# State-space layer: logarithms of the step sizes in PSUM, a sixth pair by seven products, and a new order of calls

### What does this kernel compute?

```python
h = x * rsqrt(mean(x * x) + EPS) * norm_w
gate, hBC, dt = split(einsum('bsd,od->bso', h, in_proj_w))
hid, B, C = split(silu(causal_conv(hBC, conv_w, conv_b)))      # 4 taps
dt = softplus(dt + dt_bias)                                    # 128 heads
A_cs = cumsum(-exp(A_log) * dt, per chunk)
M = einsum('bcihn,bcjhn->bcijh', Ch, Bh) * L                   # L = exp(segsum(A))
Y_diag = einsum('bcijh,bcjhp->bcihp', M, hid * dt)
states = einsum('bclhn,bhcl,bclhp->bchpn', Bh, exp(A_last - A_cs), hid * dt)
Y_off = einsum('bclhn,bchpn,bhcl->bclhp', Ch, prev_states, exp(A_cs))
y = group_rms_norm((Y_diag + Y_off + Dp * hid) * silu(gate)) * gnorm_w
x = layernorm(x + x + einsum('bsd,od->bso', y, out_proj_w))
x = layernorm(x + ffn(x))                                      # int32 weights with scales
```

### Which lines change?

`FAST` goes from 6 to 5: tiles 10 and 11 become a pair by seven products. The PSUM banks of the ordinary tiles swap, so that the pairs go on from them, and the step sizes' projection takes the other bank with them. The logarithms `ln_t` leave SBUF: ScalarE writes them to `turn_bank`, VectorE subtracts in place there and adds from there. All calls between head and tail stand in a new order on all five engines; the work that they do is otherwise the same. The core of the diff (reordered calls are shown for the start of TensorE's and GpSimd's lists alone):

```diff
-FAST = 6
+FAST = 5
...
     if k < 2 * FAST:
-        return k % 2
-    return (k // 2 - FAST + 1 + k % 2) % 2
+        return (k + FAST) % 2
+    return (k // 2 + 1 + k % 2) % 2
...
         u_t = sb("u_t", [P, TOKENS], F32, steps)
-        ln_t = sb("ln_t", [P, TOKENS], F32, steps)
...
-                nc.scalar.activation(dt_t[:, part], proj[1][:, part], ACT.Identity, bias=dt_bias_col).then_inc(sp_act, 1)
+                nc.scalar.activation(dt_t[:, part], proj[1 - bank_of(0)][:, part], ACT.Identity, bias=dt_bias_col).then_inc(sp_act, 1)
...
                     act.wait_ge(sp_dve, hf + 1)
-                    nc.scalar.activation(ln_t[:, part], u_t[:, part], ACT.Ln).then_inc(sp_act, 1)
+                    nc.scalar.activation(turn_bank[hf][:, :], u_t[:, part], ACT.Ln).then_inc(sp_act, 1)
...
                     act.wait_ge(sp_act, 8 + hf)
                     act.wait_ge(sp_dve, 3 + hf)
-                    nc.scalar.activation(u_t[:, part], ln_t[:, part], ACT.Exp, scale=-1.0).then_inc(sp_act, 1)
+                    nc.scalar.activation(u_t[:, part], turn_bank[hf][:, :], ACT.Exp, scale=-1.0).then_inc(sp_act, 1)
...
                 dve.wait_ge(sp_pool, hf + 1)
-                nc.vector.tensor_tensor(ln_t[:, part], ln_t[:, part], e_t[:, part], ALU.subtract).then_inc(sp_dve, 1)
+                nc.vector.tensor_tensor(turn_bank[hf][:, :], turn_bank[hf][:, :], e_t[:, part], ALU.subtract).then_inc(sp_dve, 1)
             for hf, part in enumerate(halves):
                 dve.wait_ge(sp_dve, 5 + hf)
-                nc.vector.scalar_tensor_tensor(dt_t[:, part], dt_t[:, part], 0.0, ln_t[:, part], ALU.max, ALU.add)\
+                nc.vector.scalar_tensor_tensor(dt_t[:, part], dt_t[:, part], 0.0, turn_bank[hf][:, :], ALU.max, ALU.add)\
...
                 tok = slice(hf * HALF, (hf + 1) * HALF)
-                three_passes(proj[1][:, tok], [lambda t: dtw_hi_part[:, t * P:t * P + P], lambda t: dtw_lo_part[:, t * P:t * P + P]],
+                three_passes(proj[1 - bank_of(0)][:, tok], [lambda t: dtw_hi_part[:, t * P:t * P + P], lambda t: dtw_lo_part[:, t * P:t * P + P]],
...
@@ GpSimd
-            split_lo(3)
             split_out_lo(0)
             gate_lo(0)
+            gate_lo(1)
+            split_lo(3)
             token_sums(0)
-            gate_lo(1)
             split_lo(4)
+            split_lo(5)
             suffix_sums()
-            split_lo(5)
             gate_lo(2)
             gate_lo(3)
+            token_sums(1)
             split_out_lo(1)
+            token_sums(2)
+            token_sums(3)
+            split_lo(6)
+            token_sums(4)
+            hidden_lo(0)
+            token_sums(5)
+            token_sums(6)
             split_out_lo(2)
-            for n in range(1, 5):
-                token_sums(n)
-            split_lo(6)
+            token_sums(7)
             split_lo(7)
-            hidden_lo(0)
+            token_sums(8)
             hidden_lo(1)
-            token_sums(5)
             hidden_lo(2)
-            token_sums(6)
             after_mixes(0)
-            gate_lo(4)
             split_lo(8)
             hidden_lo(3)
-            split_out_lo(3)
             split_lo(9)
-            split_lo(10)
-            token_sums(7)
+            token_lo(0)
+
+            combine(5)
+            gated(0)
+            gate_lo(4)
             gate_lo(5)
-            token_sums(8)
-            gated(0)
-            hidden_lo(4)
-            hidden_lo(5)
-            token_lo(0)
             token_lo(1)
             gate_lo(6)
             gate_lo(7)
-            split_lo(11)
-
-            combine(6)
+            hidden_lo(4)
+            hidden_lo(5)
+            quarters_lo_a(5)
+            split_out_lo(3)
+            quarters_lo_b(5)
             token_lo(2)
             hidden_lo(6)
+            token_lo(3)
+
+            combine(6)
             after_mixes(1)
-            gate_lo(8)
+            hidden_lo(7)
             quarters_lo_a(6)
             quarters_lo_b(6)
-            hidden_lo(7)
-            token_lo(3)
+            split_out_lo(4)
+            gate_lo(8)
 
             combine(7)
-            split_out_lo(4)
-            gate_lo(9)
...
@@ TensorE
+            turn(1)
             project(4, 0)
-            turn(1)
+            turn(2)
             project(4, 1)
-            turn(2)
             project(5, 0)
+            project(5, 1)
             turn(3)
-            project(5, 1)
             project(6, 0)
             project(6, 1)
+            project(7, 0)
             turn(4)
-            project(7, 0)
             project(7, 1)
-            turn(5)
             prefix(0)
             within_chunk(0)
+            turn(5)
             prefix(1)
+            project(8, 0)
             turn(6)
-            project(8, 0)
+            project_c(1)
+            turn_y(0)
             project(8, 1)
-            project_c(1)
             project(9, 0)
             project(9, 1)
-            project(10, 0)
-            project(10, 1)
-            turn_y(0)
+            project_gate(1)
             turn(7)
-            project_gate(1)
             prefix(2)
-            project(11, 0)
+            out_proj(0)
             turn(8)
-            project(11, 1)
-            out_proj(0)
+
+            product_1(5)
+            product_2(5)
+            product_3(5)
+            product_4(5)
+            product_5(5)
+            product_6(5)
+            product_7(5)
             within_chunk(1)
+            prefix(3)
+            turn(9)
 
             product_1(6)
-            turn(9)
-            prefix(3)
             product_2(6)
+            product_3(6)
             turn(10)
-            product_3(6)
             product_4(6)
-            turn(11)
             product_5(6)
             turn_y(1)
+            turn(11)
             product_6(6)
             product_7(6)
             project_gate(2)
...
```

More of the change, by code:

```diff
@@ L522, in _ @@
             load_tile(6)
-            load_tile(7)
             load_cs(0)
             load_cs(1)
+            load_tile(7)
+            load_tile(8)
             load_gate(1)
-            for n in range(8, 12):
+            for n in range(9, 12):
                 load_tile(n)
@@ L539, in _ @@
             load_gate(3)
-            load_cs(3)
-            load_tile(18)
-            load_tile(19)
             load_out(2)
+            for n in range(18, 22):
+                load_tile(n)
+            load_gate(4)
             load_cs(4)
+            load_tile(22)
             load_c(3)
[L546 to L550, removed]
+            for n in range(23, 26):
+                load_tile(n)
             load_cs(5)
-            load_tile(24)
-            load_tile(25)
             load_out(3)
@@ L558, in _ @@
             load_out(4)
-            load_cs(6)
-            for n in range(28, 31):
+            for n in range(28, 32):
                 load_tile(n)
             load_gate(6)
-            load_tile(31)
+            load_out(5)
+            load_tile(32)
+            load_cs(6)
+            load_tile(33)
             load_c(4)
-            load_out(5)
-            for n in range(32, 36):
-                load_tile(n)
+            load_tile(34)
+            load_tile(35)
             load_gate(7)
             load_out(6)
+            load_tile(36)
+            load_tile(37)
             load_cs(7)
-            for n in range(36, 40):
-                load_tile(n)
[L573 to L579, removed]
+            load_cs(8)
+            load_c(5)
+            load_tile(38)
+            load_tile(39)
+            load_gate(8)
+            for n in range(40, 44):
+                load_tile(n)
             load_out(7)
@@ L583, in _ @@
             load_gate(9)
+            load_out(8)
+            load_tile(46)
+            load_tile(47)
             load_cs(9)
-            load_out(8)
-            for n in range(46, 50):
-                load_tile(n)
             load_cs(10)
+            load_c(6)
+            load_tile(48)
+            load_tile(49)
             load_gate(10)
-            load_c(6)
             load_out(9)
@@ L598, in _ @@
             load_out(10)
-            load_tile(54)
-            load_tile(55)
-            load_cs(12)
[L602 to L607, removed]
+            for n in range(54, 58):
+                load_tile(n)
+            load_gate(12)
+            load_tile(58)
+            load_tile(59)
+            load_c(7)
+            load_cs(12)
+            load_tile(60)
+            load_tile(61)
             load_out(11)
@@ L618, in _ @@
             load_out(13)
-            for n in range(68, 72):
+            for n in range(68, 71):
                 load_tile(n)
+            load_cs(15)
+            load_tile(71)
             load_gate(15)
-            load_cs(15)
             load_out(14)
@@ L866, in _ @@
             quarters_lo_b(8)
+            for n in range(12, 15):
+                gate_lo(n)
+            combine(9)
             hidden_lo(10)
             hidden_lo(11)
```

(222 more changed lines are left out.)

904 lines of the change are left out of this document (437 added, 467 removed).

### Where does the old version spend its time?

One profiled execution on the slowest core, in us unless ns is written; L12 is line 12 of the kernel. 1 busy time (PEld: TensorE's weight loads), 2 busy tenths in 40 slices (PEclk: granted clock), 3 DMA queues, 4 the chain that ended last, 5 costly groups with the idle time before them and its releaser, 6 DMA issues.

```text
span 720.0 us, 12020 instructions; the slowest of 8 cores (718.4 to 720.0 us)
## 1 busy us (share of the span) xinstructions
PE 701.7 (97%) x4188; PEld 609.8 (85%) x4188; DVE 561.2 (78%) x906; ACT 554.7 (77%) x881; POOL 595.8 (83%) x416
## 2 busy tenths in 40 slices
PE   8889999999999999999999999999999999999897
PEld 7768889888888888888888888888888888888785
DVE  4687777788888795898888887978878977789543
ACT  5977948988887976688879698978779787887641
POOL 4399799999898897999889998899879997957700
PEclk9999999999999999999999999999999999999999
DMA  6515113245423434162334344243154143425910
GB/s 205 167 34 147 50 53 104 74 135 129 109 70 82 127 87 115 45 176 61 86 98 118 93 110 140 71 134 102 31 115 135 46 117 88 108 69 168 333 57 15
DMA packets 36572, 75.69 MB, mean 105 GB/s; under 512 B 4512, under 2 KB 5024, under 8 KB 36512
## 3 DMA queue, kind: packets, MB, share of 16 engines
q1 hardware_dynamic: 36512, 74.92, 37.5%
HBM read 74.57 MB, written 0.33 MB: 104 GB/s over the span
## 4 chain that ended last, share of the span: by engine, by line
PE 75%; issue 8%; DVE 6%; POOL 5%; ACT 5%; DMA 1%; SPq 0%; POOLq 0%; DVEq 0%; ACTq 0%
PE proj L2704 35%; PE misc L2657 13%; PE proj L2657 8%; PE turn L2824 7%; DVE conv L2095 4%; PE turn L2822 2%; PE misc L2845 2%; PE misc L2874 2%; POOL hs_lo L751 2%; PE misc L2876 2%; PE misc L2875 2%; PE misc L2853 1%; POOL s_lo L707 1%; ACT conv L1282 1%; DMA xs<-x 1%
## 5 line engine op out<-in xcount | busy, mean ns | idle before, releaser
L2095 DVE SCALAR_TENSOR_TENSOR conv<-proj,par,conv 128x1023 f32<-128x1023 f32 (+2 forms) x216 | 274.7, 1280 | 24.0 <-ACT conv L1282 18.4
L751 POOL TENSOR_TENSOR hs_lo<-hs_f,hs_hi 128x896 fp32r<-128x896 f32 x63 | 136.2, 2171 | 15.7 <-ACT hs_hi L1317 12.8
L1282 ACT ACTIVATE conv<-proj,par 128x1024 f32<-128x1024 f32 x72 | 86.6, 1207 | 45.1 <-PE proj L2704 29.0
L2704 PE MATMUL proj<-h_hi,w_hi 128*128 128x512 f32 x240 | 96.5, 402 | 1.5 <-POOL s_lo L707 1.5
L2704 PE MATMUL proj<-h_lo,w_hi 128*128 128x512 f32 x240 | 93.8, 391 | 0.0
L761 POOL TENSOR_TENSOR g_lo<-g_raw,g_hi 128x512 fp32r<-128x512 f32 x64 | 85.4, 1346 | 7.6 <-ACT g_hi L1344 5.4
L2167 DVE TENSOR_TENSOR hs_f<-turn,weight 128x512 f32<-128x512 f32 (+1 forms) x128 | 73.6, 616 | 21.7 <-PE turn L2824 21.6
L1288 ACT ACTIVATE conv<-conv 128x1024 f32<-128x1024 f32 x72 | 76.0, 1057 | 9.1 <-DVE conv L2095 8.8
L707 POOL TENSOR_TENSOR s_lo<-s_raw,w_hi 128x1024 fp32r<-128x1024 f32 x30 | 72.2, 2408 | 6.2 <-ACT w_hi L1197 4.6
L779 POOL TENSOR_TENSOR wo_lo<-wo_raw,wo_hi 128x512 fp32r<-128x512 f32 x56 | 74.2, 1344 | 2.2 <-ACT wo_hi L1396 2.2
L2704 PE MATMUL proj<-t_hi,w_hi 128*128 128x512 f32 x180 | 74.8, 415 | 0.9 <-ACT proj L1218 0.5
(11 more groups left out here) (233 smaller groups left out, 1851.8 us busy)
## 6 DMA issues: line engine op xcount, KB each, us to landing
w_raw<-in_w SPq DMA_DIRECT2D x72, 256.0 KB, 2.6
g_raw<-in_w SPq DMA_DIRECT2D x64, 256.0 KB, 5.0
wo_raw<-out_w SPq DMA_DIRECT2D x56, 256.0 KB, 5.1
f_raw<-w_ffn SPq DMA_DIRECT2D x11, 768.0 KB, 14.4
decay<-cs_rows SPq DMA_DIRECT2D x16, 512.0 KB, 6.6
xs<-x SPq DMA_DIRECT2D x4, 512.0 KB, 6.9
w_c<-in_w SPq DMA_DIRECT2D x8, 256.0 KB, 5.3
s_raw<-out_w SPq DMA_DIRECT2D x4, 256.0 KB, 2.9
```

The source lines that it names most:

```text
L751: nc.gpsimd.tensor_tensor(hs_lo[:, p % 2, :, part], hs_f[:, p % 2, :, part], hs_hi[:, p % 2, :, part].bitcast(F32), ALU.subtract).then_inc ...
L1282: nc.scalar.activation(conv[:, k % CONV_SLOTS, :], proj[bank_of(k)][:, :], ACT.Identity, scale=tap_col(g, ct, TAPS - 1), bias=bias_col(g, ...
L2095: nc.vector.scalar_tensor_tensor(dst[:, back:], src[:, 0:TOKENS - back], tap_col(g, ct, TAPS - 1 - back), dst[:, back:], ALU.mult, ALU.add)\
L2704: ins = nc.tensor.matmul(dst, (quarter_hi, quarter_lo)[a](j, n, i), tokens[b](i), start=start and i + a + b == 0, stop=i + a == 2, skip_gr ...
```

### How fast was the old version?

| | |
|---|---|
| time, median of 3 runs | 722.45 us (722.01 to 731.83) |
| profiled execution: its time, its span | 721.86 us, 720.0 us |
| spans of the 8 cores | 718.4 to 720.0 us |
| busy TensorE (matmul) | 701.7 us, 97% |
| busy VectorE, ScalarE, GpSimd | 561.2, 554.7, 595.8 us |
| TensorE's busy time from 0 to 36, 36 to 72, 680 to 720 us | 31.46 of 36, 34.01 of 36, 34.94 of 40 us |
| TensorE waits for the step sizes (dt_t of VectorE) | 2.0 us in two waits |
| granted clock from 36 to 72 and from 648 to 680 us | 0.95, 0.95 |

### What was predicted before the run?

TensorE was taken to bound the kernel, busy 701.7 of 720.0 us. 722.45 less 1.4 (pair), 2.3 (head) and 0.3 (order), plus 0.5 (GpSimd), gave 719.0 us, range 715.8 to 722.3 us.

### Faster or slower?

The kernel now needs 0.63% less time.

The changed kernel takes 719.3 us against 722.6 us for the kernel before, both as medians of 19 runs. Some executions are slowed on one die and are left out of every ratio here: the ratio of the undisturbed runs is 0.9937, with a 95% interval from 0.9915 to 0.9959, which is 4.5 us faster (3.0 to 6.1 us), within 2%.

The account below looks back on a forecast made before the run.

Parts of the forecast that it names:

- The new order finds little: From 72 to 648 us TensorE has about 4 us of idle time in all; the new order gains 0.3 us.
- The sixth pair: Tiles 10 and 11 by seven products: 42 matmuls instead of 48, 0.23 us apart, saving 1.4 us.
- The head: First 150 us: logarithm subtractions at about 0.7 us each shorten TensorE's idling; 1.2 to 3.7 us gained, likeliest 2.3.
- the half chance: Head: if TensorE's idling goes, a half chance that most of the 1.7 us clock cost behind it goes too.
- GpSimd at the first pair: GpSimd, full ahead of the first product pair, gets 4.4 us more work, token sums due 5.5 us sooner; 0.5 us charged.
- The way to 725 us: GpSimd about 5.5 us late at the first product pair; TensorE waits for token sums and the clock falls: 725 us.

### Why the predicted time was right and its account was not

The measured 719.3 us is 0.3 us from the forecast of 719.0 us, and inside its range; by the ratio the gain is 4.5 us where the forecast had 3.5 us. Of the four terms of its sum (the pair 1.4 us, the head 2.3 us, the order 0.3 us, less 0.5 us for GpSimd) one was right, and the errors of the others cancelled: the time was hit by luck.

Lost time below is TensorE's: the distance from each group of matmuls to the next beyond what the quickest groups of the same shape take, as the median of the 8 cores. Ratios are to the kernel before.

**Main cause.** The gain comes from the new order of calls behind 180 us. With that part of the order alone put into the old kernel, without the pair and without the logarithms in PSUM, the ratio is 0.9944: 4.0 us (3.2 to 4.9), where the whole change measures 4.5 us (3.0 to 6.1). With it taken out of the changed kernel the ratio is 1.0027, slower than before. It shows in the waits for GpSimd: TensorE's waits for GpSimd's low parts and gated product fall from 4.1 to 1.1 us in the first of these two kernels, by one wait in each of the stretches 216 to 288, 540 to 576 and 648 to 680 us (0.9, 0.7 and 1.3 us), and within these TensorE is busy for 2.9 us more. In the second kernel all three waits are back. Whether GpSimd's own list does it or those of the engines that feed it wasn't separated.

**"The new order finds little", 0.3 us: the step that failed.** It was worth 3.2 us of lost time behind 216 us. The forecast took 4 us of idle time between 72 and 648 us as a bound, and skipped the tail. The tail gives most in one place: from 648 to 680 us the lost time falls from 4.7 to 3.3 us. In the middle the order saves 1.8 us (216 to 288 and 540 to 576 us), which is almost half of an idle time that the forecast had treated as fixed. The three waits stood in the trace of the kernel before, each with its releaser on GpSimd, an engine that was busy for 83% of the span and could be early by another order, as the changed kernel shows.

**The sixth pair, 1.4 us: right.** Six matmuls of 512 columns less, 0.23 us apart: without its lost time TensorE has 673.8 us of work before and 672.4 us after. With the two tiles ordinary again in the new order the kernel was 3.3 us slower than the changed kernel. GpSimd then idled 5 us near 120 us and TensorE waited 0.94 us for it at 153 us; so part of the rest belongs to the match of order and pair, and not all of it is placed.

**The head, 2.3 us: the mechanism was right, the net was wrong.** The forecast had the subtractions on the logarithms fall to 0.7 us, TensorE's wait for the step sizes go, and with half a chance the fall of the clock behind it. The subtractions fell from 1.77 to 0.70 us and the wait went. With the logarithms in PSUM as the only change the kernel gains 1.8 us (ratio 0.9975), with a granted clock of 1.00 on all 8 cores from 40 to 44 us. In the kernel before it had been 0.58 there, a mean between the levels of 1.2 and 2.4 GHz, on three cores and 1.00 on the other five with the same wait; the forecast had read the slowest core alone. So the half chance came true there. The Trainium skill says in "SBUF — State Buffer", section "Who interferes with whom", that a VectorE instruction with two SBUF inputs contends with a GpSimd instruction that reads SBUF. The trace agrees: the subtraction takes 1.77 us with both inputs in SBUF beside GpSimd, and 0.70 us with one in PSUM; and of the two additions that follow in the kernel before, both with two inputs in SBUF, the one that began while GpSimd idled took 0.68 us and the other, beside GpSimd, 1.75 us. But the new order put seven calls of ScalarE ahead of the first tap of tile 1, and TensorE waits 2.80 us in the place of 2.0 us, with a clock of 0.57 to 0.66 behind it on four of the 8 cores. Between 36 and 180 us the changed kernel loses 0.7 us more than the one before. So the head gave nothing in the changed kernel. Moving the tap forward again changed nothing that can be measured (ratio 0.9938 against 0.9937): the sums over chunks then wait 1.6 us for GpSimd.

**GpSimd at the first pair, 0.5 us charged: about nothing.** The forecast feared that GpSimd would be late with the token sums, which must be ready two tiles sooner, and put that at 5.5 us; two tiles are 48 matmuls of 0.23 us, 11 us, and the first product of a pair did start at 116.0 us and not at 126.5. GpSimd was full there (18.00 of 18 us from 72 to 90), but its new list ended the last token sum at 80 us and not at 98 us and used the 4.4 us that it had idled from 72 to 96 us, and no wait of TensorE for a token sum came up. The way to 725 us did not come.

**What stays open.** The gains measured one at a time don't add up: the order behind 180 us 4.0 us, the logarithms 1.8 us and the pair's 1.4 us make 7.2 us against 4.5 us. The difference lies ahead of 180 us. There the new order by itself loses 2.9 us more than the old one: 1.6 us between 36 and 45 us, where both additions on the step sizes run beside GpSimd (3.44 us for the two, and 2.35 us in the old order) and TensorE waits 3.0 us for them and not 2.0, and 1.1 us between 144 and 162 us behind a low part of GpSimd. The logarithms in PSUM and the pair only take most of that back. Which calls of the early order are to blame wasn't tried beyond ScalarE's first tap, and no run here shows why the clock falls on some cores and not on others with the same wait.

### What carries over to other kernels?

When an engine at 97% is the bound, the few per cent left are waits with names. Add up the waits by releaser over the whole span, the tail too, before calling an order spent: if the releaser has idle time of its own, as GpSimd had here with 17%, a new order may make it early. Test a new order by switching lists halfway, where both have made the same calls, in both directions: a whole order that measures as nothing (ratio 0.9993) had 4 us to give in its second part. And look at the clock of every core: the time is that of the slowest one, and medians of the cores hide what a wait costs it.

### What did the runs show of the hardware?

- Behind the same wait the granted clock fell on some cores and not on others. With 2.0 us idle in two waits it was 0.58 in the next 4 us on three of 8 cores (matmuls of 512 columns 0.43 us apart and not 0.23) and 1.00 on five; behind one wait of 2.8 us for a tap, 0.57 to 0.66 on four and 1.00 on four. With the logarithms in PSUM as the only change, and neither wait, it was 1.00 on all 8.
- An addition of 128x512 with both inputs in SBUF took 1.75 us beside a GpSimd instruction, and 0.68 us when it began while GpSimd idled; with one operand in PSUM it took 0.68 us in either place.
- Near the end core 7 of the kernel before had a clock of 0.59 from 668 to 672 us behind a wait of 1.3 us, and the other seven cores a clock of 1.00. With the logarithms alone moved, three cores fell there, and their spans were 718.5 to 719.5 us against 717.4 to 718.1 us of the others.
